# Two attention stages: one pool of eight PSUM banks, score products in runs, the output bias on GpSimd, a new order of pieces

**Profiler page.** How to read it: one execution, slowest core, us unless ns; L and a number is a source line. 1 busy time by engine, 2 the same in 40 slices (tenths; PEclk the granted TensorE clock), 3 DMA queues, 4 the chain that set the end, 5 groups by cost and what they waited for, 6 DMA issues and landing times.

```text
span 1866.7 us, 38162 instructions
## 1 busy us (share of the span) xinstructions
PE 1632.4 (87%) x13992; PEld 1240.0 (66%) x13992; DVE 1326.5 (71%) x2572; ACT 1202.9 (64%) x2131; POOL 885.0 (47%) x734
## 2 busy tenths in 40 slices
PE   5699999999999889868988988898889968996987
PEld 4567777777777567746666666666666547775977
DVE  5667777777777868745666666677666757876976
ACT  1267777767777668726666666676666636777875
POOL 3245555555555230235655666656666326532432
PEclk9699999999999989968999999999999778998999
DMA  8456666667677410055666766666666514553775
GB/s 251 90 138 160 157 160 152 168 155 159 159 153 161 110 60 1 23 115 123 150 141 145 148 145 139 138 151 150 143 147 144 121 50 169 217 245 125 257 251 181
DMA packets 151338, 273.02 MB, mean 146 GB/s; under 512 B 39776, under 2 KB 66016, under 8 KB 143968
## 3 DMA queue, kind: packets, MB, share of 16 engines
q1 hardware_dynamic: 151152, 270.57, 57.7%
HBM read 85.80 MB, written 55.57 MB: 76 GB/s over the span
## 4 chain that ended last, share of the span: by engine, by line
PE 44%; POOL 14%; DMA 13%; DVE 12%; issue 6%; SPq 6%; ACT 5%; POOLq 0%; DVEq 0%; ACTq 0%
PE L_misc L462 9%; PE L_s_bank L482 9%; PE L_eo L568 7%; DMA L_kqq<-L_kqq 7%; POOL L_kqq L364 6%; PE L_misc L469 6%; DVE L_negm L692 4%; DMA L_prob<-hidden_scratch 3%; SPq L260 3%; POOL L_kqq L408 3%; PE L_t_bank L500 2%; POOL L_cT L394 2%; PE L_t_bank L1128 2%; PE L_s_bank L838 2%; POOL L_hl L411 2%
## 5 line engine op out<-in xcount | busy, mean ns | idle before, releaser
L692 DVE TENSOR_REDUCE L_negm<-L_s_bank 128x2 f32<-128x512 f32 x1024 | 661.7, 682 | 365.2 <-PE L_s_bank L482 364.5
L592 ACT ACTIVATE L_prob<-L_t_bank 128x512 f32<-128x512 f32 x1024 | 573.9, 597 | 314.4 <-PE L_t_bank L500 305.3
L482 PE MATMUL L_s_bank<-L_kst,L_qst 48*128 48x256 f32 x2048 | 442.3, 327 | 61.5 <-DVE L_negm L692 45.7
L500 PE MATMUL L_t_bank<-L_qst,L_kst 50*128 50x256 f32 x2048 | 435.1, 325 | 25.0 <-ACT L_prob L592 20.1
L482 PEld LDWEIGHTS L_s_bank<-L_kst,L_qst 48*128 48x128 f32 x2048 | 302.1, 195 | 216.4 <-DVE L_negm L692 118.9
L500 PEld LDWEIGHTS L_t_bank<-L_qst,L_kst 50*128 50x128 f32 x2048 | 299.4, 195 | 39.5 <-ACT L_prob L592 28.5
L568 PE MATMUL L_eo<-L_prob,L_vext 128*17 128x256 f32 x4096 | 270.6, 395 | 3.4 <-ACT L_prob L592 3.3
L364 POOL TENSOR_TENSOR L_kqq<-L_kqq,L_z 128x1024 f32<-128x1024 f32 x64 | 151.0, 2381 | 164.1 <-DMA L_kqq<-L_kqq 164.1
L411 POOL TENSOR_TENSOR L_hl<-L_kqq,L_hl 128x1024 fp32r<-128x1024 f32 x64 | 152.1, 2377 | 62.3 <-ACT L_hl L624 59.5
L568 PEld LDWEIGHTS L_eo<-L_prob,L_vext 128*17 128x17 f32 x4096 | 102.8, 99 | 99.8 <-issue 13.3
L612 ACT ACTIVATE L_kqq<-L_misc,L_bqk 128x256 f32<-128x256 f32 x256 | 107.4, 474 | 73.1 <-PE L_misc L462 52.1
(11 more groups left out here) (200 smaller groups left out, 2753.7 us busy)
## 6 DMA issues: line engine op xcount, KB each, us to landing
L_kst<-L_hl SPq DMA_DIRECT2D x384, 128.0 KB, 3.4
L_qst<-L_hl SPq DMA_DIRECT2D x384, 128.0 KB, 4.1
hidden_scratch<-L_prob SPq DMA_DIRECT2D x28, 1024.0 KB, 3.8
L_prob<-hidden_scratch SPq DMA_DIRECT2D x18, 1024.0 KB, 6.3
c_scratch<-L_cT SPq DMA_DIRECT2D x32, 512.0 KB, 4.9
L_z<-r_scratch SPq DMA_DIRECT2D x64, 256.0 KB
L_cT<-c_scratch SPq DMA_DIRECT2D x32, 512.0 KB, 3.6
L_kqq<-L_kqq SPq DMA_DIRECT2D x64, 256.0 KB, 4.4
```

The source lines that it names most:

```text
L482: mm = pe.matmul(s_bank[k % 2][:, t, :], qst[n % 2][rows, j, t, P * qt:P * (qt + 1)], kst[n % 2][rows, j, t, :], start=True, stop=True)
L500: mm = pe.matmul(t_bank[k % 2][:, t, :], kst[n % 2][rows, j, t, P * kt:P * (kt + 1)], qst[n % 2][rows, j, t, :], start=True, stop=True)
L592: act.activation(prob[h][:, kt, j, :, :], t_bank[k % 2][:, :, :], ACT.Exp, scale=HD ** -0.5).then_inc(sem["act_p"], 1)
L692: dve.tensor_reduce(negm[:, h, 0, :].rearrange("p (j t q) -> p j t q", j=HJ, t=KT)[:, j, :, qt], s_bank[k % 2][:, :, :], AX.X, ALU.max, ne ...
```

**Starting point.**

| what | before |
|---|---|
| median of three runs | 1873.82 us (1870.23 to 1876.03) |
| the profiled execution's span | 1866.7 us |
| TensorE, VectorE, ScalarE, GpSimd busy over the span | 87%, 71%, 64%, 47% |
| first attention, 300 to 500 us: TensorE busy, its granted clock | 193.78 us, 1.00 |
| second attention, 1200 to 1400 us: TensorE busy, its granted clock | 177.12 us, 0.95 |
| second attention, 1200 to 1400 us: GpSimd busy | 125.78 us |

**Computes.**

```python
x = x + L0_xattn(layernorm(x), ctx, ctx)   # q, k, v, o: x @ W + b + 2 * (x @ A @ B)
x = x + L0_ffn(layernorm(x))               # sqrt((x@cos)^2 + (x@sin)^2)
x = x + L1_xattn(layernorm(x), ctx, ctx)   # q and k rotated: q*cos + rotate_half(q)*sin
x = x + L1_ffn(layernorm(x))               # quantised, 256 -> 1024 -> 256
# attention, each head:
scores = einsum('bhqd,bhkd->bhqk', q, k) / 4
ctx = einsum('bhqk,bhkd->bhqd', softmax(scores), v)
y = ctx @ Wo + bo
```

**Change tried.** All eight banks become one pool. BANK gives each of the 16 score products (s0 to s15), the 16 transposed ones (t0 to t15), the products with v (p0, p1) and the other pieces a bank for each layer, and HELD lists for each whose read-out it waits for. PAIR gives the slots at which the pairs are issued. The sum of the rotation goes to kqr in place of kq. The output bias, before a seventh product of the output projection, is added to the residual by GpSimd (piece xb). PLACE is new for both layers, and some waits between stages move with it.

```diff
+PAIR = (
+    (0, 0, 2, 3, 4, 4, 4, 5, 5, 5, 7, 7, 8, 9, 13, 14),
+    (2, 2, 2, 4, 4, 5, 6, 6, 10, 10, 13, 13, 15, 15, 15, 15),
+)
 BANK = (
-    {"xT": 0, "q": 0, "k": 0, "v": 2, "mT0": 2, "mT1": 2, "o": 1},
...
+    {"s0": 5, "s1": 0, "s2": 1, "s3": 7, "s4": 0, "s5": 2, "s6": 4, "s7": 0, "s8": 2, "s9": 4, "s10": 6, "s11": 1, "s12": 0, "s13": 5, "s14": 7,
...
+    turned = kqr if rope else kq
...
+                for n in due("xb", i, k):
+                    pool.wait_ge(sem["bo"], 1)
+                    pool.wait_ge(sem["pool_xn"], n + 1)
+                    xr = x_res[:, 2 * (n - lo):2 * (n - lo) + 2, :]
+                    pool.tensor_tensor(xr, xr, bo[:, :].unsqueeze(1).to_broadcast([P, NT, D]), ALU.add).then_inc(sem["pool_b"], 1)
...
-                        pool.tensor_tensor(kq[:, :, :, :], kq[:, :, :, :], kqr[:, :, :, :], ALU.add).then_inc(sem["sum"], 1)
+                        pool.tensor_tensor(turned, kq[:, :, :, :], kqr[:, :, :, :], ALU.add).then_inc(sem["sum"], 1)
...
-                        after(sp, sem["sum"], n - lo)
+                        after(sp, sem["pool_low"], n)
...
-            if x == "o":
-                pe.matmul(bank[x][:, t, :], pick[:, :], bohl[:, :], start=True, stop=False)
...
-            after(pe, sem["dve_s"], 16 * n + k - 1)
+            read_out(f"s{k}", n)
...
-            after(pe, sem["act_p"], 16 * n + k - 1)
+            read_out(f"t{k}", n)
...
-                first = scores(i + 1, k) if on(i + 1) else iter(())
-                second = scores_T(i, k) if on(i) else iter(())
-                for _ in range(KT):
-                    next(first, None)
-                    next(second, None)
+                for j in (j for j, slot in enumerate(PAIR[layer]) if slot == k):
+                    first = scores(i + 1, j) if on(i + 1) else iter(())
+                    second = scores_T(i, j) if on(i) else iter(())
+                    for _ in range(KT):
+                        next(first, None)
+                        next(second, None)
...
-                        after(act, sem["pool_low"], n)
+                        after(act, sem["pool_low"], lo if rope else n)
+                        if rope:
+                            after(act, sem["sum"], n - lo)
```

More of the change, by code:

```diff
@@ L72 @@
 PLACE = (
[16 rows of a table removed]
[12 rows of a table added]
+)
+PAIR = (
+    (0, 0, 2, 3, 4, 4, 4, 5, 5, 5, 7, 7, 8, 9, 13, 14),
+    (2, 2, 2, 4, 4, 5, 6, 6, 10, 10, 13, 13, 15, 15, 15, 15),
 )
 BANK = (
-    {"xT": 0, "q": 0, "k": 0, "v": 2, "mT0": 2, "mT1": 2, "o": 1},
-    {"xT": 0, "q": 1, "k": 2, "v": 1, "mT0": 1, "mT1": 2, "o": 0},
[6 rows of a table added]
 )
 HELD = (
[6 rows of a table removed]
[41 rows of a table added]
 )
@@ L149, in __init__ @@
         self.bo = sb("bo", [P, D])
-        self.bohl = sb("bohl", [P, D], F32R)
-        self.pick = sb("pick", [P, P], F32R)
         self.bst = sb("bst", [P, 16, 6])
@@ L161, in __init__ @@
         self.misc = [ps(f"misc{j}", [P, KT, S]) for j in range(3)]
+        self.banks = [t[:, j, :, :] for t in (self.s_bank, self.t_bank) for j in range(2)] + [t[:, :, :] for t in (self.eo, *self.misc)]
 def attention(core, layer, sem, f_sem, tiles, w, x_res, stats, extent, consts, src, scratch):
@@ L180, in attention @@
     negm, mhi, mT, less_high, den, rden = tiles.negm, tiles.mhi, tiles.mT, tiles.less_high, tiles.den, tiles.rden
-    bqk, bvc, bo, bohl, pick, bst, mvt = tiles.bqk, tiles.bvc, tiles.bo, tiles.bohl, tiles.pick, tiles.bst, tiles.mvt
+    bqk, bvc, bo, bst, mvt = tiles.bqk, tiles.bvc, tiles.bo, tiles.bst, tiles.mvt
     kq, kqr, cs = tiles.kq, tiles.kqr, tiles.cs
@@ L191, in attention @@
     nmr, rstd = stats[:, :, 0], stats[:, :, 1]
[L192 to L195, removed]
+    misc, bank = tiles.misc, {n: tiles.banks[j] for n, j in BANK[layer].items()}
+    turned = kqr if rope else kq
     ident, eps = consts["ident"], consts["eps"]
@@ L200, in attention @@
     sem = dict(sem, **core.sems(f"L{layer}", "b_load w_load rstd ones_set bvx ones0 pe_bo bo whl_q whl_k whl_v whl_o"
-                                + (" rot prod sum" if rope else " lora lora_w less v_set eo_set pick high_c"
+                                + (" rot prod sum" if rope else " lora lora_w less v_set high_c"
                                    " x_load0 x_load1 x_load2 x_load3 x_load4 ident")))
@@ L215, in attention @@
     weights = 16 * 4 * (1 if rope else 3)
-    lora_banks = (misc[0], misc[1], s_bank[0], s_bank[1])
+    lora_banks = (misc[0], misc[1], tiles.banks[0], tiles.banks[1])
     LOADED = (0, 8, 22, 36, 50, TILES)
@@ L228, in sync_begin @@
             sp.wait_ge(sem["c_store"], 16 * lo)
+            sp.wait_ge(sem["pool_b"], lo)
         else:
@@ L340, in gpsimd_begin @@
             ins.then_inc(sem["v_set"], 1)
[L341 to L345, removed]
         else:
             pool.wait_ge(sem["pe_o"], lo)
-        pool.memset(bohl[:, :].bitcast(F32), 0.0).then_inc(sem["bo"], 1)
         pool.wait_ge(sem["b_load"], biases)
@@ L407, in step @@
                         pool.wait_ge(sem["prod"], 2 * (n - lo + 1))
-                        pool.tensor_tensor(kq[:, :, :, :], kq[:, :, :, :], kqr[:, :, :, :], ALU.add).then_inc(sem["sum"], 1)
+                        pool.tensor_tensor(turned, kq[:, :, :, :], kqr[:, :, :, :], ALU.add).then_inc(sem["sum"], 1)
                 for n in due("hl", i, k):
                     pool.wait_ge(sem["high_kq"], n + 1)
-                    pool.tensor_tensor(KQ_LOW, kq[:, :, :, :], KQ_HIGH.bitcast(F32), ALU.subtract).then_inc(sem["pool_low"], 1)
+                    pool.tensor_tensor(KQ_LOW, turned, KQ_HIGH.bitcast(F32), ALU.subtract).then_inc(sem["pool_low"], 1)
                 for n in due("yl", i, k):
@@ L431, in tensor_begin @@
             pe.wait_ge(sem["ident"], 16)
-            pe.wait_ge(sem["pick"], 3)
             pe.wait_ge(sem["lora_w"], 4)
@@ L437, in tensor_begin @@
         mm.then_inc(sem["pe_bo"], 1)
-        pe.wait_ge(sem["bo"], 4)
+        pe.wait_ge(sem["bo"], 1)
         for n in "qkvo":
@@ L449, in read_out @@
                     of = n - back
-                    if other == "xT":
+                    if other[1:].isdigit():
+                        j = int(other[1:])
+                        pe.wait_ge(*{"s": (sem["dve_s"], 16 * of + j + 1), "t": (sem["act_p"], 16 * of + j + 1),
+                                     "p": (sem["act_eo"], 2 * of + j + 1)}[other[0]])
+                    elif other == "xT":
                         pe.wait_ge(sem["dve_xT"], of + 1)
@@ L465, in project_rows @@
         def project_rows(x, t, act):
-            if x == "o":
-                pe.matmul(bank[x][:, t, :], pick[:, :], bohl[:, :], start=True, stop=False)
             for j, (k, cw, ca) in enumerate((k, cw, ca) for cw, ca in TERMS for k in range(KT)):
-                mm = pe.matmul(bank[x][:, t, :], act[:, ca, k, P * t:P * (t + 1)], whl[x][:, cw, k, :], start=j == 0 and x != "o", stop=j == 5)
+                mm = pe.matmul(bank[x][:, t, :], act[:, ca, k, P * t:P * (t + 1)], whl[x][:, cw, k, :], start=j == 0, stop=j == 5)
             return mm
@@ L476, in scores @@
                 pe.wait_ge(sem[f"stack{h}"], 96 * (n + 1))
-            if rope and n == lo and k == 0:
-                pe.wait_ge(f_sem["act_sq"], B)
-            after(pe, sem["dve_s"], 16 * n + k - 1)
+            read_out(f"s{k}", n)
             rows = slice(64 * u, 64 * u + ROWS)
             for t in range(KT):
-                mm = pe.matmul(s_bank[k % 2][:, t, :], qst[n % 2][rows, j, t, P * qt:P * (qt + 1)], kst[n % 2][rows, j, t, :],
+                mm = pe.matmul(bank[f"s{k}"][:, t, :], qst[n % 2][rows, j, t, P * qt:P * (qt + 1)], kst[n % 2][rows, j, t, :],
                                start=True, stop=True)
@@ L492, in scores_T @@
                 pe.wait_ge(sem["ones0"], 64)
-                if rope:
-                    pe.wait_ge(f_sem["dve_xT"], B)
             if k % 8 == 0:
                 pe.wait_ge(sem[f"m_load{h}"], 16 * (n + 1))
-            after(pe, sem["act_p"], 16 * n + k - 1)
+            read_out(f"t{k}", n)
             rows = slice(64 * u, 64 * u + ROWS + 2)
             for t in range(KT):
-                mm = pe.matmul(t_bank[k % 2][:, t, :], kst[n % 2][rows, j, t, P * kt:P * (kt + 1)], qst[n % 2][rows, j, t, :],
+                mm = pe.matmul(bank[f"t{k}"][:, t, :], kst[n % 2][rows, j, t, P * kt:P * (kt + 1)], qst[n % 2][rows, j, t, :],
                                start=True, stop=True)
@@ L561, in step @@
                                 pe.wait_ge(sem["act_v"], n + 1)
-                                after(pe, sem["act_eo"], 2 * n + h)
-                                if n == 0 and h == 0:
-                                    pe.wait_ge(sem["eo_set"], 1)
+                                read_out(f"p{h}", n)
                             for kt in range(NT):
@@ L567, in step @@
                                     head = HT * t + HJ * h + j
```

(38 more changed lines are left out.)

**Estimate beforehand.** It took TensorE to bound the first attention and the loop through one buffer the second; 30 us and 60 us saved made 90 us together, so 1785 us, range 1735 to 1835.

**Outcome.** The kernel now needs 1.7% less time.

The changed kernel takes 1839.64 us (median of four runs, 1836.9 to 1841.44), against 1872.03 us for the kernel before beside it: a ratio of 0.9827, interval 0.9806 to 0.9848, so 32 us faster. The profiled runs differ by 1866.7 - 1838.1 = 28.6 us.

What follows compares the result with a forecast made beforehand.

Steps and rivals of the forecast that it cites:

- The first attention: First attention stage, taken as bound by TensorE: 1.3 us a batch saved over 32 batches, 42 us, counted as 30.
- two switches of product shape: First attention, TensorE: score products in seven runs a batch after nine before, saving about 2 x 0.2 us a batch.
- two bias products: First attention, TensorE: the two bias products of a batch go, about 0.12 us each.
- one wait for a buffer: First attention, once a batch: the 0.7 us wait for a score buffer may go, as score products get more buffers.
- The second attention: Second attention, bound by a one-buffer loop: some 3.4 us leave it, 21.2 to 18.7 us a batch, 60 us over about 24.
- the floor near TensorE's 17.5 us: Second attention: once the buffer loop is shortened, TensorE near 17.5 us a batch, and GpSimd, were to be the floor.
- The strongest way to end slower: Both stages: unread projection in shared banks holds up score products 2 us a batch, loop unrelieved, about 1910 us; slower 0.08.

**Why the prediction was wrong.**

It said faster, which held, and 88 us faster, of which 32 came. The main cause of the outcome: the second attention got 52.7 us shorter, and the first, where 30 us were expected, came out 7.5 us later in the profiled run, because TensorE's score products now wait once a batch for their stacked operands, the tiles that SyncE fills by twelve DMAs from k and q once their high and low parts are made. Of the 61 us that the profiled run is short of the 90 us that were summed up, 37.5 lie in the first attention, 7.3 in the second and 16.6 in the stages between and behind them.

- The first attention: this is the step that failed most. The prediction took TensorE as the bound, since it was idle for only 3%, and summed what the change took off it: two switches of product shape, two bias products, one wait for a buffer, 1.3 us a batch and 30 us counted. The buffer wait, put at 0.7 us, was 0.33 us a batch in the trace before (3.6 us in eleven batches); the 0.70 us are VectorE's reduction, not TensorE's wait for it. That TensorE got less to do was right, and the 1.3 us were even too low: with a third of the stacking DMAs left out (the score products then read rows of an earlier batch) and the rest as changed, TensorE was busy without a gap at 16.12 us a batch against 17.91 before, and the kernel took 1761.92 us. But the new order puts k's projection in slots 3 and 4 of the step just before its batch's score products, where the old one had it at the end of the step before that. From the last product of k's projection to the batch's first score product it was 19.7 us in the old order. In the new one TensorE has 11.0 us of work in between, while eviction, split on GpSimd, six DMA issues and landing took 12.0 to 13.8 us in the batches of 200 to 500 us, and the batch became 18.55 us. The forecast put this path's length nowhere.
- The waits (17.2 us in eleven batches, 1.6 us each) also cost clock: behind four of the eleven the granted clock was 0.50 for a while. What is left of the batch over the 16.12 us, 0.8 us on average, is put down to that; it is a difference, and no run here took the clock by itself.
- That it was the order and not the bias on GpSimd: with the old tables back, the bias still added on GpSimd but behind the split of k and q, the batch was 17.73 us and the kernel took 1822.74 us, faster than with the new tables. That run took the shared banks of the first attention back too; that these do not hold TensorE up is shown by the 16.12 us above, with all of them in place. The removed bias products gave 17.91 to 17.73, some 0.18 us a batch, against 0.24 forecast.
- What holds the path is not SyncE's issues alone: with the issues of one half split over two queues the batch stayed at 18.75 us, and a stacking DMA took a median of 5.0 us to land in place of 3.8.
- The second attention: expected 21.2 to 18.7 us a batch and 60 us in all; measured 21.48 to 19.96 us a batch and 52.7 us. The step here was that writing the rotation's sum into the second buffer lets the next eviction go ahead, so that the high and the low part, 3.4 us, leave the loop. The low part did not leave it: it reads the second buffer now, and the next batch's rotating DMA, which overwrites that buffer, waits for it (the diff has this wait). What left the loop is most of the time of the evictions, which had waited for the low part. With the sum put back into the first buffer and all else as changed, the next rotating DMA was issued 2.28 us behind the low part, the batch was 21.48 us and the kernel took 1878.03 us; in the changed kernel it was issued 0.74 us behind. With the swap alone in the kernel before, that gap stayed at 4.8 us, the batch at 21.27 us and the time at 1869.63 us: in the old order the evictions end some 4.7 us behind the low part either way, and SyncE issues stacking DMAs ahead of the rotating one.
- What keeps the second attention from the floor near TensorE's 17.5 us is the stacking path again. In the changed kernel the high part waits for the landing of the stacking DMAs of the batch ahead, 16.1 us behind that batch's low part, while the sum has been ready for 3.7 us; TensorE's score products wait for them as well, 37.1 us in the twenty batches of 1000 to 1400 us. With the rotating DMAs, which stand ahead of them on SyncE, issued by ScalarE, the batch fell to 19.33 us and the granted clock rose from 0.94 to 1.00; how much each of the two gave is open.
- That 52.7 us came near the 60 is in part luck: 1.5 us a batch in place of 2.5, but over all 32 batches in place of 24. The stage's first score products start at 808.4 us before and 818.9 us after, behind all products of the cos/sin layer, so that the score products of all 32 came behind it.
- The strongest way to end slower, an unread projection in a shared bank that holds up the score stream, did not happen in the first attention: at 16.12 us a batch and TensorE without a gap there is no room for it.
- The remainder: the stretch from the last transposed score product to the last layer grew by 7.8 us, to 43.7 us. It was 37.3 to 43.1 us in the seven other kernels with the new second attention and 35.6 us in the one with the old, so some of it goes with the new tables; no run isolated it. The last layer took 325.4 us in place of 319.6; in the seven other kernels run here that have the same last layer it took 317.9 to 321.7 us, so that difference lies in the run and not in the change. The first attention's end varies too: in three kernels in which it is the same, the next layer began at 666.4, 671.7 and 673.7 us. So "no gain" is safe there, "7.5 us lost" is one run.

**What to carry to other kernels.**

An engine that is 97% busy hides rings that are almost as long: before summing what is taken off it, follow a batch's data from a projection through evictions, splits and DMAs to its first use, and count the slots that a new order leaves for that path. When a second buffer frees one writer, ask who overwrites the second buffer and waits now: here the low part stayed in the loop. Undo one part and try one part alone, since here only both together gained. And a wait that a new order opens on TensorE can cost its length and half clock after it.

**What the runs showed of the hardware that was not expected.**

- The same stacking bytes from two issuing queues took longer to land (medians 3.8 us from one queue, 5.0 us from two) and took a larger share of the DMA engines (0.70 and 0.81) at nearly the same 153 and 152 GB/s. The Trainium skill, page "DMA: Bandwidth & Descriptors", section "Issuing engines are not separate DMA queues", says that starting DMAs from several engines saves only the issuing time, since they run on the same 16 DMA engines; these runs agree, and here the issuing time saved was lost again in the landing.
- In the first attention, where the granted clock of the kernel before was 1.00 from 200 to 500 us, it was 0.97 after the change, with 0.50 (1.2 GHz) in 404 to 406 us, behind a wait of 2.75 us that ended at 402.59. The length of the wait alone did not decide it: behind one of 2.13 us that ended at 383.55 the clock stayed at 1.00, and behind two in a row of 0.93 and 0.56 us it fell to 0.52 in 424 to 426 us.
- One stacking DMA in three less, in one of the two attentions, took the ratio from 0.9827 to 0.9405, more than the whole change had brought.
